# Graph-attention kernel on eight cores: inputs laid out by partition and loaded in halves, the first product's passes reordered, the second graph's norms moved

## The chip, the cores and the metric

The kernel runs on all 8 cores of one Trainium2 chip. Each core works alone on its own share; the cores exchange nothing. Its time is the device time in microseconds (us) of the slowest core.

## What is computed

Sixteen graphs of 512 nodes with 384 features each pass through two residual blocks. The first block holds two layers of graph attention, the second one layer of another kind. All is float32 in and out.

```python
h = relu(layernorm(x))
for l in range(2):                                  # first block
    u_left  = h @ (h @ W_left[l].T).T  / sqrt(384)
    u_right = h @ (h @ W_right[l].T).T / sqrt(384)
    u = u_left * triu(adj) + u_right * swap(triu(adj, 1))
    e = exp(u) * adj
    ctx = e / sum(e) @ (h @ W_lin[l].T + b_lin[l])
    h = relu(layer_norm(ctx, ln_a[l], ln_b[l]))
x = x + h
h = relu(layernorm(x))                              # second block
p = softmax(h @ h.T / sqrt(384)) * adj;  attn = p / sum(p)
ctx = above(attn) @ h_left + diag(attn) * h_self + below(attn) @ h_right
x = x + relu(layernorm(ctx) * gamma + beta)
```

## The kernel before

Each core has two graphs, x = 0 and 1. Rows are tiled in NB = 4 blocks of P = 128 partitions, features in NC = 3 chunks of 128. Six stages s run one after another: stages 0 and 1 are the first layer of graph 0 and 1, stages 2 and 3 the second layer, stages 4 and 5 the last block. Work of neighbouring stages is interleaved.

Products have nearly full float32 precision by splitting: every operand is a high part (rounded to fp32r by ScalarE) and a low part (what is left, a subtraction by VectorE or GpSimd), and a product is three matmuls: high by high, high by low, low by high. They accumulate in four PSUM banks called ring, used in turn in the order of the list JOBS (line 86); the scores have four banks of their own. wait_bank (726) makes TensorE wait until the job four places earlier has been read.

Each engine has its own program with the order written out by hand, tied together by semaphores. What matters here is the start:

- SyncE (SP, 313 to 367) issues nearly all loads on its queue: blocks 0 and 2 of graph 0, then, once block 0 has landed, chunks 0 and 2 of the weight W_lin, its bias, weights 0 and 1, the four blocks of graph 1, the adjacency of graph 0 (one transposed load, four of upper rows), vectors, weight 3. ScalarE issues blocks 1 and 3 on its queue (600), and chunk 1 of W_lin after block 0 has landed (604).
- VectorE measures each block as it lands (first_stats, 1111: one statistics instruction and one aggregation a block), then goes through pre_scale (1101), a chain of ten small dependent instructions (lines 1097, 1060 to 1067, 1099) that gives scale and shift of every row, and normalizes blocks 1 to 3 (pre_norm, 1105); ScalarE normalizes block 0 (597). Chain steps are generators, so that other work can be put between them.
- TensorE first runs WARM_UP = 26 matmuls on constants (980; each is two instructions in the trace, so 52), then transposes(0) (882), then first_values (827), the product of the features with W_lin for four row blocks, then for each stage mix_keys "ml" and "mr" (762), which make the mixed features for the left and the right scores, and the scores themselves.
- GpSimd makes the low parts of the weights (L439 for W_lin, L390 in split_w for the others). It starts when VectorE has normalized block 3 (436).
- ScalarE rounds the high parts of features (612, 615), of weights (498), of values (519) and of mixed features (mixed_hi_of, 507).
- VectorE makes the low parts of the features (1402, 1407) and of the mixed features (mixed_lo_of, 1289, instruction at 1293), adds the bias (values_bias, 1311), completes the adjacency (mirror_adj, 1389) and masks the scores (mask_of, 1322). In its main program first_stats(1), pre_scale and pre_norm of the second graph stand at 1412, ahead of the loop over s, and so ahead of the low parts of "ml" in stage 0.

"ml" of stage 0 takes k outside: all of its three banks are full only at its end. Its banks are those of row blocks 0 to 2 of first_values (freed by values_bias); "mr" takes the bank of row block 3 and then those of the first two "ml" pieces (freed by mixed_lo_of).

## Time and profile before

| | us |
|---|---|
| median of 3 runs | 272.09 |
| shortest, longest run | 272.07, 298.5 |
| the profiled execution | 272.01 |
| its span on core 0, the slowest | 270.5 |
| spans of the eight cores | 269.3 to 270.5 |
| TensorE busy in the span of core 0 | 252.3 |
| VectorE, GpSimd, ScalarE busy | 169.4, 122.3, 110.2 |

How to read it: the profile is one execution, its clock starts at the first instruction of a core. A row of a timeline names the start, how long the engine was at it, the engine, the line of the kernel, what was written from what, and how many instructions of the kind follow each other (xN); in brackets stands how long the engine was idle before and what ended that. Matmuls are pipelined, so each overlaps the next: the distance of the starts is their real price. PE is TensorE, DVE VectorE, ACT ScalarE, POOL GpSimd. A time of a DMA runs from its issue to the landing of its last byte.

### The profile page before, as it was taken

The page shows a single profiled execution, that of the slowest core. Times are in us where ns is not written, and L with a number is a line of the kernel's source. Part 1 is how long each engine was busy: PE and PEld are TensorE (multiplying, and loading weights), DVE is VectorE, ACT ScalarE, POOL GpSimd, SP SyncE. Part 2 cuts the span into 40 slices and gives each one's busy share as a digit, 9 for nine tenths or more (in the row PEclk, how much of TensorE's full clock was granted, in tenths as well). Part 3 has the DMA queues.
Part 4 walks back from the last instruction along what each step waited for, and adds up shares of the span by engine and source line. Part 5 has one row for each costly group of instructions (what it writes and reads, how often), then busy time and mean ns, then how long its engine had stood idle before and what let it go on. Part 6 is the DMA issues. An engine that isn't in the chain of part 4 may idle for free.

```text
span 270.5 us, 4912 instructions; the slowest of 8 cores (269.3 to 270.5 us)
## 1 busy us (share of the span) xinstructions
PE 252.3 (93%) x1438; PEld 236.1 (87%) x1438; DVE 169.4 (63%) x508; ACT 110.2 (41%) x201; POOL 122.3 (45%) x136
## 2 busy tenths in 40 slices
PE   5899999999999999999999999999999999999910
PEld 5788699889999889999898999999998999999910
DVE  1648834145648143749437888937967667855895
ACT  2462325553176522275633218732445654224110
POOL 2197007744069800066540625995319643502470
PEclk9999999999999999999999999999999999999995
DMA  6997005924100300000011000000000000000302
GB/s 147 283 298 225 0 4 99 310 87 122 46 2 0 87 0 2 1 2 1 0 44 47 0 0 2 1 0 2 0 0 6 0 0 2 1 2 0 116 30 87
DMA packets 8697, 13.94 MB, mean 52 GB/s; under 512 B 736, under 2 KB 7136, under 8 KB 8672
## 3 DMA queue, kind: packets, MB, share of 16 engines
q1 hardware_dynamic: 8240, 13.05, 16.7%
q10 hardware_dynamic: 432, 0.59, 0.7%
q8 instruction: 12, 0.20, 0.3%
q14 instruction: 13, 0.11, 0.1%
HBM read 12.06 MB, written 1.57 MB: 50 GB/s over the span
## 4 chain that ended last, share of the span: by engine, by line
PE 82%; DVE 8%; issue 5%; DMA 2%; POOL 1%; DVEq 0%; ACT 0%; ACTq 0%; POOLq 0%
PE ring L716 15%; PE ring L718 15%; PE ring L717 15%; PE score L717 7%; PE score L716 7%; PE score L718 7%; PE ring L897 2%; PE ring L772 2%; PE ring L773 2%; PE ring L776 2%; DMA xres<-in_x 2%; PE ring L790 2%; PE score L975 1%; PE ring L822 1%; POOL w_lo L439 1%
## 5 line engine op out<-in xcount | busy, mean ns | idle before, releaser
L409 POOL TENSOR_TENSOR td<-td,adjt 128x512 f32<-128x512 f32 x13 | 16.6, 1292 | 64.5 <-ACT td L536 64.5
L403 POOL TENSOR_TENSOR d_lo<-td,d_hi 128x512 fp32r<-128x512 f32 (+1 forms) x22 | 30.2, 1393 | 14.9 <-ACT d_hi L565 14.9
L716 PE MATMUL ring<-w_hi,ht_hi 128*128 128x384 f32 x96 | 32.3, 337 | 0.0
L718 PE MATMUL ring<-w_hi,ht_lo 128*128 128x384 f32 x96 | 32.3, 337 | 0.0
L717 PE MATMUL ring<-w_lo,ht_hi 128*128 128x384 f32 x96 | 32.3, 336 | 0.0
L716 PE MATMUL score<-ht_hi,mix 128*128 128x256 f32 (+2 forms) x96 | 31.4, 327 | 0.0
L717 PE MATMUL score<-ht_lo,mix 128*128 128x256 f32 (+2 forms) x96 | 31.1, 324 | 0.0
L718 PE MATMUL score<-ht_hi,mix 128*128 128x256 f32 (+2 forms) x96 | 30.9, 322 | 0.0
L1293 DVE TENSOR_TENSOR mix<-ring,mix 128x512 fp32r<-128x512 f32 x24 | 15.8, 687 | 23.4 <-ACT mix L512 23.2
L716 PE MATMUL ring<-hl_hi,d_hi 128*128 128x386 f32 x84 | 28.6, 341 | 0.0
L718 PE MATMUL ring<-hl_hi,d_lo 128*128 128x386 f32 x84 | 28.5, 340 | 0.0
L717 PE MATMUL ring<-hl_lo,d_hi 128*128 128x386 f32 x84 | 28.5, 339 | 0.0
L390 POOL TENSOR_TENSOR w_lo<-w_stage,w_hi 128x384 fp32r<-128x384 f32 x21 | 21.3, 1045 | 7.7 <-ACT w_hi L498 7.7
L512 ACT ACTIVATE mix<-ring 128x512 fp32r<-128x512 f32 x24 | 13.5, 599 | 24.6 <-PE ring L718 15.7
L565 ACT ACTIVATE d_hi<-td 128x512 fp32r<-128x512 f32 (+1 forms) x24 | 15.7, 667 | 15.6 <-POOL td L409 7.5
L716 PEld LDWEIGHTS score<-ht_hi,mix 128*128 128x128 f32 x96 | 18.0, 188 | 1.2
L717 PEld LDWEIGHTS score<-ht_lo,mix 128*128 128x128 f32 x96 | 18.1, 188 | 1.1
L718 PEld LDWEIGHTS score<-ht_hi,mix 128*128 128x128 f32 x96 | 18.1, 188 | 1.1
L571 ACT ACTIVATE xhat<-ring,small 128x384 f32<-128x384 f32 x16 | 9.3, 581 | 23.3 <-DVE small L1128 23.3
L718 PEld LDWEIGHTS ring<-w_hi,ht_lo 128*128 128x128 f32 x96 | 18.0, 188 | 0.0
L716 PEld LDWEIGHTS ring<-w_hi,ht_hi 128*128 128x128 f32 x96 | 18.0, 188 | 0.0
L717 PEld LDWEIGHTS ring<-w_lo,ht_hi 128*128 128x128 f32 x96 | 18.0, 188 | 0.0
(184 smaller groups left out, 629.5 us busy)
## 6 DMA issues: line engine op xcount, KB each, us to landing
w_stage<-in_w SPq DMA_DIRECT2D x7, 576.0 KB, 4.9
adjt<-in_adjt SPq DMA_DIRECT2D x2, 1024.0 KB, 9.8
xres<-in_x SPq DMA_DIRECT2D x6, 192.0 KB, 9.0
vec<-in_vec SPq DMA_DIRECT2D x1, 960.0 KB, 11.1
out<-xres SPq DMA_DIRECT2D x1, 768.0 KB, 3.8
out<-xres SPq DMA_DIRECT2D x4, 192.0 KB, 1.9
adjt<-in_w SPq DMA_DIRECT2D x1, 576.0 KB, 9.0
vec<-in_vec SPq DMA_DIRECT2D x1, 576.0 KB, 11.9
```

The costliest lines, as they stand in the source:

```text
L390: pool.tensor_tensor(w_lo[:, n % 3, k, :], stage_of(n)[:, k, :], w_hi[:, n % 3, k, :].bitcast(F32), ALU.subtract).then_inc(w_lo_done, 1)
L403: pool.tensor_tensor(d_lo[:, J, 0:w], td[:, J, 0:w], d_hi[:, J, 0:w].bitcast(F32), ALU.subtract).then_inc(weight_lo, 1)
L409: pool.tensor_tensor(td[:, J, 0:S], td[:, J, 0:S], adjt[s % 2][:, J, :], ALU.mult).then_inc(weight_done, 1)
L512: act.activation(hi[:, k, :], bank(name, s, k)[:, :], ACT.Copy).then_inc(mixed_hi, 1)
L565: act.activation(d_hi[:, J, 0:w], td[:, J, 0:w], ACT.Copy).then_inc(weight_hi, 1)
L571: act.activation(rows_of[q][:, b, :], bank("c", q, b)[:, 0:H], ACT.Copy, scale=rden[:, b:b + 1]).then_inc(context_read, 1)
L716: pe.matmul(dst, a[0], b[0], start=start, stop=False)
L717: pe.matmul(dst, a[0], b[1], start=False, stop=False)
L718: return pe.matmul(dst, a[1], b[0], start=False, stop=stop)
L772: pe.matmul(bank(name, s, c)[:, :], w[0], high, start=k == 0, stop=False)
L773: pe.matmul(bank(name, s, c)[:, :], w[1], high, start=False, stop=False)
L1293: dve.tensor_tensor(lo[:, k, :], bank(name, s, k)[:, :], hi[:, k, :].bitcast(F32), ALU.subtract).then_inc(mixed_lo, 1)
```

## The change

The host lays the inputs out anew. x becomes [graph, partition, block, feature], so a partition's rows of blocks 0 and 1 are one run of 3,072 bytes where each row was a run of 1,536 in a place of its own. The weights, the transposed adjacency and the upper adjacency rows are arranged in the same way (runs of 4,608, 8,192 and 5,120 bytes). Graph 0 is loaded in two halves, one on SyncE's queue and one on ScalarE's. The wait for block 0 ahead of the first weights goes. The loads of graph 1 (two halves) are issued ahead of weight 1. The upper adjacency rows are one transfer instead of four. VectorE's first_stats waits for halves.

first_values goes through all four row blocks with high by high, then with the features' low parts, and only then with the weight's low parts. Warm-up goes from 26 to 21. Of the second graph's norms only first_stats(1) stays ahead of the loop; the steps of pre_scale come between the low parts of "mr" in stage 0, and pre_norm(1) after mirror_adj(0).

```diff
-WARM_UP = 26
+WARM_UP = 21
@@ sync: loads
-                sp.dma_start(stage_of(n), w_in[n // 3, n % 3].rearrange("(c p) o -> p c o", p=P)
+                sp.dma_start(stage_of(n), w_in[n // 3, n % 3]
             def load_adj(x):
-                sp.dma_start(adjt[x][:, :, :], adjt_in[x].rearrange("(b p) s -> p b s", p=P)).then_inc(adj_loaded[x], 16)
-                for J in range(NB):
-                    sp.dma_start(adjn[x][:, AT[J]:AT[J + 1]], adj_in[x, J * P:(J + 1) * P, J * P:S]
-                                 ).then_inc(adj_loaded[x], 16)
-
-            def load_x(x, b):
-                sp.dma_start(xres[x][:, b, :], x_in[x, b * P:(b + 1) * P, :]).then_inc(x_loaded[x][b], 16)
+                sp.dma_start(adjt[x][:, :, :], adjt_in[x]).then_inc(adj_loaded[x], 16)
+                sp.dma_start(adjn[x][:, 0:AT[NB]], adj_in[x]).then_inc(adj_loaded[x], 16)
+
+            def load_x(x, half):
+                two = slice(2 * half, 2 * half + 2)
+                sp.dma_start(xres[x][:, two, :], x_in[x, :, two, :]).then_inc(x_loaded[x][half], 16)
...
-            for b in range(0, NB, 2):
-                load_x(0, b)
-            sp.wait_ge(x_loaded[0][0], 16)
+            load_x(0, 0)
             for k in (0, 2):
-                sp.dma_start(stage_of(2)[:, k, :], w_in[0, 2, k * P:(k + 1) * P, :]).then_inc(first_w_loaded[k], 16)
+                sp.dma_start(stage_of(2)[:, k, :], w_in[0, 2, :, k, :]).then_inc(first_w_loaded[k], 16)
             sp.dma_start(vec[:, V_LIN, :], vec_in[:, V_LIN, :]).then_inc(lin_loaded, 16)
             load_w(0)
+            for half in range(2):
+                load_x(1, half)
             load_w(1)
-            for b in range(NB):
-                load_x(1, b)
             load_adj(0)
@@ scalar
-            for b in range(1, NB, 2):
-                act.dma_start(xres[0][:, b, :], x_in[0, b * P:(b + 1) * P, :]).then_inc(x_loaded[0][b], 16)
+            act.dma_start(xres[0][:, 2:NB, :], x_in[0, :, 2:NB, :]).then_inc(x_loaded[0][1], 16)
+            act.dma_start(stage_of(2)[:, 1, :], w_in[0, 2, :, 1, :]).then_inc(first_w_loaded[1], 16)
             act.wait_ge(const_done, 1)
             act.activation(pt[:, 3, 0:P], minus_r[:, :].bitcast(F32), ACT.Copy)
-            act.wait_ge(x_loaded[0][0], 16)
-            act.dma_start(stage_of(2)[:, 1, :], w_in[0, 2, P:2 * P, :]).then_inc(first_w_loaded[1], 16)
@@ tensor: first_values
-                for pair, hi_done, lo_done in (((0, 1), half_hi, half_lo), ((2, 3), ht_hi_done, ht_lo_done)):
+                halves = (((0, 1), half_hi, half_lo), ((2, 3), ht_hi_done, ht_lo_done))
+                for pair, hi_done, _ in halves:
                     for k in range(NC):
                         pe.wait_ge(first_w_hi, k + 1)
                         pe.wait_ge(hi_done, k + 1)
                         for b in pair:
                             pe.matmul(bank("hl", 0, b)[:, 0:H], feat(0, k, b * P, (b + 1) * P)[0], weight(2, k)[0],
                                       start=k == 0, stop=False)
+                for pair, _, lo_done in halves:
+                    for k in range(NC):
+                        pe.wait_ge(lo_done, k + 1)
+                        for b in pair:
+                            pe.matmul(bank("hl", 0, b)[:, 0:H], feat(0, k, b * P, (b + 1) * P)[1], weight(2, k)[0],
+                                      start=False, stop=False)
+                for pair, _, _ in halves:
                     for k in range(NC):
                         pe.wait_ge(first_w_lo, k + 1)
                         for b in pair:
-                            pe.matmul(bank("hl", 0, b)[:, 0:H], feat(0, k, b * P, (b + 1) * P)[0], weight(2, k)[1],
-                                      start=False, stop=False)
-                    for k in range(NC):
-                        pe.wait_ge(lo_done, k + 1)
-                        for b in pair:
-                            m = pe.matmul(bank("hl", 0, b)[:, 0:H], feat(0, k, b * P, (b + 1) * P)[1], weight(2, k)[0],
+                            m = pe.matmul(bank("hl", 0, b)[:, 0:H], feat(0, k, b * P, (b + 1) * P)[0], weight(2, k)[1],
                                           start=False, stop=k == NC - 1)
@@ vector
-                    dve.wait_ge(x_loaded[x][b], 16)
+                    dve.wait_ge(x_loaded[x][b // 2], 16)
...
-            finish(pre_scale(first_stats(1)))
-            pre_norm(1, xfirst1)
+            second = first_stats(1)
...
                 if s == 0:
+                    scaling = pre_scale(second)
+                    for k in range(NC):
+                        mixed_lo_of(s, "mr", [k])
+                        for _ in range(5):
+                            next(scaling, None)
                     mirror_adj(0)
-                mixed_lo_of(s, "mr")
+                    pre_norm(1, xfirst1)
+                else:
+                    mixed_lo_of(s, "mr")
```

## Rows read from the trace of the kernel before

**Rows 1.** The page: its head line and part 1, TensorE's share of the span.
```profile
span 270.5 us, 4912 instructions; the slowest of 8 cores (269.3 to 270.5 us)
...
PE 252.3 (93%) x1438; PEld 236.1 (87%) x1438; DVE 169.4 (63%) x508; ACT 110.2 (41%) x201; POOL 122.3 (45%) x136
```

**Rows 2.** Waits of TensorE over the whole span: total, times, longest us.
```profile
PE score L897 <- DVE xhat L1108: 1.2, 1, 1.2
PE ring L716 <- DVE mix L1293: 0.6, 1, 0.6
PE ring L839 <- POOL w_lo L439: 0.4, 1, 0.4
```

**Rows 3.** Timeline of TensorE, core 0: start, duration, then the instruction.
```profile
11.90 1.58 PE L897 MATMUL score<-ident,xhat 128*128 128x128 f32 x12 [1.16 <-DVE xhat L1108]
...
13.35 1.29 PE L834 MATMUL ring<-w_hi,ht_hi 128*128 128x384 f32 x6
...
17.33 1.22 PE L834 MATMUL ring<-w_hi,ht_hi 128*128 128x384 f32 x6
...
20.48 0.39 PE L772 MATMUL ring<-ht_hi,w_hi 128*128 128x512 f32 x1
...
28.62 0.40 PE L718 MATMUL ring<-ht_hi,w_lo 128*128 128x512 f32 x1
...
29.64 0.48 PE L716 MATMUL ring<-ht_hi,w_hi 128*128 128x512 f32 x1 [0.63 <-DVE mix L1293]
```

**Rows 4.** Timeline of VectorE, core 0, up to the first scale chain.
```profile
3.99 1.02 DVE L1085 BATCH_NORM_STATS2 stats<-xres 128x6 f32<-128x384 f32 x2 [3.99 <-DMA xres<-in_x]
...
7.30 0.56 DVE L1085 BATCH_NORM_STATS2 stats<-xres 128x6 f32<-128x384 f32 x1 [2.21 <-DMA xres<-in_x]
...
8.78 0.17 DVE L1097 TENSOR_SCALAR small<-moments 128x4 f32<-128x4 f32 x1
```

**Rows 5.** Timeline of GpSimd, core 0: the first weight's low parts.
```profile
12.75 2.96 POOL L439 TENSOR_TENSOR w_lo<-td,w_hi 128x384 fp32r<-128x384 f32 x3 [9.83 <-DVE xhat L1108]
```

**Rows 6.** Timeline of VectorE and ScalarE, core 0, from 21 to 39 us.
```profile
21.51 1.01 DVE L1085 BATCH_NORM_STATS2 stats<-xres 128x6 f32<-128x384 f32 x2
...
23.96 1.35 DVE L1097 TENSOR_SCALAR small<-moments 128x4 f32<-128x4 f32 x1
...
26.56 1.58 ACT L512 ACTIVATE mix<-ring 128x512 fp32r<-128x512 f32 x3 [4.34 <-PE ring L776]
...
27.65 1.25 DVE L1108 TENSOR_SCALAR adjn<-xres,moments,small 128x384 f32<-128x384 f32 x3
...
28.82 1.88 DVE L1293 TENSOR_TENSOR mix<-ring,mix 128x512 fp32r<-128x512 f32 x3
...
30.61 0.91 DVE L1393 COPY_PREDICATED adjn<-low,adjt 128x128 f32<-128x128 int32 x4
...
38.41 0.30 DVE L1335 COPY_PREDICATED score<-low,score 128x128 f32<-128x128 int32 x1 [2.87 <-PE score L718]
```

**Rows 7.** Stretches, core 0: busy per engine, clock, DMA share, GB/s last.
```profile
2.00:5.00 3.00, 1.93 (x9) 1.96 (x10) 1.01 (x3) 1.59 (x2) 0.92 (x8) 1.00 0.98 223
...
5.00:6.00 1.00, 1.00 (x7) 1.00 (x7) 0.09 (x2) 0.00 (x0) 0.00 (x0) 1.00 0.45 72
...
6.00:9.00 3.00, 3.00 (x26) 3.00 (x26) 1.52 (x6) 0.85 (x3) 0.00 (x0) 1.00 0.98 313
...
53.00:55.00 2.00, 2.00 (x10) 1.63 (x9) 1.50 (x3) 2.00 (x4) 0.01 (x1) 1.00 0.93 382
```

**Rows 8.** TensorE on core 7 (two rows), then on core 3 (two).
```profile
3.08 8.88 PE L981 MATMUL score<-below,ident 128*128 128x128 f32 x52 [3.08 <-POOL hl_lo L385]
...
11.80 1.36 PE L897 MATMUL score<-ident,xhat 128*128 128x128 f32 x11
...
3.07 7.43 PE L981 MATMUL score<-below,ident 128*128 128x128 f32 x52 [3.07 <-POOL hl_lo L385]
...
11.37 1.58 PE L897 MATMUL score<-ident,xhat 128*128 128x128 f32 x12 [0.87 <-DVE xhat L1108]
```

More of the change, by code:

```diff
@@ L188, in gnn_kernel @@
         w_loaded = [sem(f"w_loaded{q}") for q in range(4)]
-        x_loaded = [[sem(f"x_loaded{x}_{b}") for b in range(NB)] for x in range(2)]
+        x_loaded = [[sem(f"x_loaded{x}_{half}") for half in range(2)] for x in range(2)]
         adj_loaded = [sem(f"adj_loaded{x}") for x in range(2)]
@@ L1389, in mirror_adj @@
             def mirror_adj(x):
-                dve.wait_ge(adj_loaded[x], 16 * (1 + NB))
+                dve.wait_ge(adj_loaded[x], 16 * 2)
                 for J in range(NB):
@@ L1524 @@
         L0_gnn_W_left[1], L0_gnn_W_right[1], L0_gnn_W_lin[1],
-        L1_gnn_W_left, L1_gnn_W_right, L1_gnn_W_self)]).reshape(3, 3, H, H))
+        L1_gnn_W_left, L1_gnn_W_right, L1_gnn_W_self)]).reshape(3, 3, NC, P, H).transpose(0, 1, 3, 2, 4))
     vec = np.stack([np.asarray(v) for v in (
@@ L1533 @@
                        np.asarray(L0_gnn_ln_b[0]).reshape(NC, P)]).transpose(2, 0, 1))
-    arrays = {"x": np.asarray(x), "adj": np.asarray(adj), "adjt": np.swapaxes(np.asarray(adj), 1, 2)}
+    rows = np.asarray(x).reshape(B, NB, P, H).transpose(0, 2, 1, 3)
+    adjacency = np.asarray(adj)
+    uppers = np.concatenate([adjacency[:, J * P:(J + 1) * P, J * P:S] for J in range(NB)], axis=2)
+    turned_adj = np.swapaxes(adjacency, 1, 2).reshape(B, NB, P, S).transpose(0, 2, 1, 3)
+    arrays = {"x": rows, "adj": uppers, "adjt": turned_adj}
     per_core = [{**{f"in_{n}": f(a[c * BC:(c + 1) * BC]) for n, a in arrays.items()},
```

## The prediction

> **What bounds the kernel now.** I read the page first: TensorE is busy in 93% of the span, and the eight cores' spans lie within 1.2 us of each other, the longest, core 0's, at 270.5 us [rows 1]. So the question is only where TensorE stands still, and the second view is the list of what it waited for. Beside the start-up it is nearly empty: 1.2 us for the normalized rows, 0.6 us for a low half of a mixed feature, 0.4 us for a low half of a weight [rows 2]. All three lie in the first 30 us, and the change works on all three. From 30 us on TensorE runs without a wait until the last blocks, and every later load and product is released by earlier products, so what is won ahead of 30 us should move the whole rest forward one for one.
>
> Third, TensorE's timeline in that stretch [rows 3]. Twelve transposes start at 11.90, first_values at 13.35, mix_keys(0, "ml") at 20.48. "ml" is 27 matmuls, and nine more make the first piece of "mr", whose last one starts at 28.62: 35 intervals in 8.14 us, 0.233 us each, without a gap. The next matmul starts at 29.64, 1.02 us later.
>
> Fourth, what sets 11.90 is VectorE [rows 4]: blocks 0 and 1 are measured at 3.99, then it waits 2.21 us for block 2, measures blocks 2 and 3 from 7.30, and the scale chain starts at 8.78, 1.48 us after block 2 landed. From there to the transposes lie 3.12 us of dependent small steps that the change leaves alone.
>
> **Part 1: the low weight passes last.** first_values has 36 matmuls of 384 columns. From 17.33 to 20.48 the last 18 of them run without a gap [rows 3], so 3.15 / 18 = 0.175 us each and 36 x 0.175 = 6.30 us. It took 20.48 - 13.35 = 7.13. The 0.83 us between them is the wait for GpSimd, whose three subtractions run from 12.75 to 15.71 [rows 5], because they start only when VectorE has written the normalized rows. In the new order 24 matmuls (4.2 us) that don't read w_lo stand ahead of the first that does: that one comes at 13.35 + 4.20 = 17.55, 1.8 us after the last piece is ready. The work is the same 36 matmuls. Gain 0.83 us. If the cover went (GpSimd 1.8 us later against TensorE) the wait would come back. What now comes closer together: all four banks are full only near the end, and mix_keys reuses the banks of blocks 0 to 2. Block 0 is full 8 matmuls (1.4 us) ahead of the end, and VectorE's bias additions take about half a microsecond each, like its other passes over 384 columns (1.01 us for two) [rows 6], so the third is done about 0.65 us into "ml", which asks for it 0.93 us in. It fits, by 0.3 us; I take no wait, with 0.3 us as the bound above.
>
> **Part 2: the second graph's norms move.** Before "ml" is rounded, VectorE measures four blocks (21.51) and then goes through the scale chain and three normalizations; the chain's first step alone takes 1.35 us where the same step took 0.17 at 8.78. So VectorE gets to the low halves of "ml" at 28.82 [rows 4, 6], although ScalarE could have given it the first high half by about 27.1 (it starts on three at 26.56 and takes 1.58 us). The second matrix "mr" needs the bank of the first "ml" low half, and that is the gap at 29.64. After the change only the measuring stays ahead of "ml" (it ends by 23.96), so the low halves follow ScalarE at once. The gap 29.64 - 28.62 - 0.23 = 0.79 us goes. The moved chain is ten steps; five follow each of the first two low halves of "mr". Behind the slow first one nine steps fill 25.31 to 27.65, 0.26 us each, so five are 1.3 us, and with a low half of 0.63 us (1.88 / 3) this is 1.93 us in the 2.10 us (9 x 0.233) that TensorE takes for a piece. That just fits, and nothing on TensorE waits for those low halves before edge_right. Last come mirror_adj (0.91 us) and pre_norm (1.25 us) behind the third low half: 2.16 us, where VectorE now stands idle 2.87 us before the first mask [rows 6]. I take the full 0.79 us. If the chain's first step took 1.35 us in its new place too, the mask would start about half a microsecond late, which TensorE would not feel at once. Lower bound of the gain: 0.4 us.
>
> **Part 3: x in two halves.** This is the open term. The same 768 KB are loaded; half 0 (blocks 0, 1) on SP's queue, half 1 on ScalarE's, and the first weights no longer wait for x but stand behind it. VectorE loses the early start: it can measure nothing before a whole half is there. Four blocks in a row take 2.45 us from the first to the scale chain (21.51 to 23.96) [rows 6], two take 1.48 us. With T0 and T1 for the landings, the chain starts at the later of T0 + 2.45 and T1 + 1.48, against 8.78 now. So the change gains only if T0 is under 6.33 and T1 under 7.30.
>
> When do they land? From 2 to 5 us the queues move 223 GB/s, or 669 of the 786 thousand bytes of x; then the rate falls to 72 GB/s for a microsecond, and it is 313 GB/s once the weights flow [rows 7]. So x was nearly all there at 5.0, and VectorE still waited until 7.30 for stragglers, a few slow packets. Early bound: 786 kB at 300 GB/s from 2 us on is 4.6, and with 0.4 us to report, my estimate, 5.0 for both: chain at 7.45, gain 1.33 us. Late bound: the stragglers come as now and hold both halves until 7.30: chain at 9.75, loss 0.97 us. I take T0 5.7 and T1 6.0, a little nearer to the early end: one transfer per queue has no change-over between transfers, there are half as many packets, and the vectors' runs of 7,680 bytes moved at 382 GB/s between 53 and 55 us [rows 7]; but a straggler of a microsecond would cost the whole half. Chain at 8.15, gain 0.63 us.
>
> That the longer run as such helps is not sure. The Trainium skill ("DMA: Bandwidth & Descriptors", Specifications) puts the least transfer for line rate at 512 bytes, and 1,536 is above that already; by that rule part 3 brings no shorter transfer and would be the late case, a sum 1.60 us worse than mine. The 382 against 313 GB/s speaks against it, though other cores were then loading too.
>
> **Part 4: five warm-up matmuls fewer.** These are ten of the 52 (two per call). At the pace of the transposes ((13.35 - 11.90)/12 = 0.12 us) that is 1.2 us. On core 0 they cost nothing, as 1.16 us lay idle behind them [rows 3]. On core 7 the warm-up lasts 8.88 us and the transposes follow at 11.80 without a gap [rows 8]: there the warm-up is the limit, and without the cut part 3 could bring nothing. With it such a core may start at 10.6, so the gain of part 3 is capped at about 1.3 us.
>
> **Other loads.** The first weights are issued at once instead of after block 0; w 1 now comes behind x 1 (768 KB, 2.5 us at 313 GB/s), but its low part is first used by "mr" at 26.8 (20.48 + 27 x 0.233), and GpSimd comes to it only after two weights of 2.96 us from 12.75 on, at 18.7. Adjacency in one issue instead of four: needed from 30 us on, landed before. All at nothing.
>
> **Sum.** 0.83 + 0.79 + 0.63 = 2.25 us. The span of 270.5 becomes 268.25; the profiled execution took 272.01, 1.5 more than its span, and agrees with the median of 272.09. Forecast 272.01 - 2.25 = 269.8 us.
>
> **Rivals.**
> (a) The stragglers stay: both halves land at 7.0 to 7.3. For it: now too x is all but there at 5.0 and waits 2.3 us. Against: fewer packets and change-overs. Part 3 costs 0.7 to 1.0 us: 272.01 - 1.62 + 0.85 = 271.2. Here the layout does not do what it says. 30%.
> (b) x lands by 5.0: sum 2.9 us, 269.1, capped by cores like 7. 20%.
> (c) A new wait in place of the old: "ml" waits for the third bias, or "mr" for a low half. Half of parts 1 and 2 goes: 270.6. 6%.
> (d) Slower than before: the clock. Core 3's warm-up ends at 10.50 and its transposes start at 11.37, 0.87 idle [rows 8]; 1.2 us shorter, and with x no earlier, the gap is 2.1 us, longer than any in these rows. If TensorE falls from 2.4 to 1.2 GHz there, what it costs can be read from the start: 52 matmuls at 0.12 are 6.2 us, but took 7.43 on core 3 and 8.88 on core 7, so 1.2 to 2.7 us on the core hit. It decides if it costs more than the sum of 2.25. Price 2.7 with x at the late end: 272.01 - 0.77 + 2.7 = 273.9; 272.5 with my x. Against: 1.16 us idle did no harm on core 0. The Trainium skill ("TensorE: Matmul & The Clock Gate", Part 1) has the slow state as the default that activity lifts and idleness brings back, which is this rival's mechanism. 4%.
> My forecast: 40%.
>
> **How the numbers follow.** The likeliest gives 269.8. The range from (b) with 0.2 us more, 268.9, to (a) with 0.2 us more, 271.4, leaves out (d) and the tails, under 2 in 10. A measurement of this kernel can tell about 2% (5.4 us) from no change. No case brings 5.4 us: all waits listed above and the 2.3 us of stragglers together are under that. Faster by over 2%: 1%; within 2%: 98%; slower: 1%.
>
> **What would show it.** Part 1: no gap among 36 matmuls of first_values, about 6.3 us from the first to "ml". Part 2: low halves of "ml" directly behind ScalarE, no wait of TensorE at "mr", the chain's steps at 0.27 us between the low halves of "mr". Part 3: VectorE's first measurement at 5.7 rather than 3.99, the scale chain at 8.15; above 8.78 is (a), at 7.5 is (b). Part 4: transposes with an idle 0.5 to 2 us ahead of them and at 0.12 us each; 0.2 us each would be (d). I am wrong if the gain of parts 1 and 2 turns up as a wait of the same length further down, or if x lands outside 5.0 to 7.3.

## Result and profile after

| | before | after |
|---|---|---|
| median of 12 runs, us | 272.14 | 273.24 |
| shortest run | 271.65 | 272.79 |
| ratio after / before | | 1.0049 [1.0031, 1.0067] |
| the profiled execution | 272.01 | 272.79 |
| spans of its cores | 269.3 to 270.5 | 267.4 to 271.2 |

Ratios here are of mean times, medians are of all runs; ratios, and the counts of cores below, leave out the executions in which the cores of a die all ran slower (one of the kernel before, at 298.5 us, and one each of e2, e6, e9 and e10, at 290 to 302 us).

The changed kernel is half a per cent slower: less than 2%, but outside the predicted range, and on the other side of zero. The first view to read is not the page but the spans of all cores, because they have come apart.

Changed kernel, every core: span and mean granted clock of TensorE.
```profile
core 0: 268.8 us, clock 0.981
core 1: 268.0 us, clock 0.985
core 2: 267.4 us, clock 0.985
core 3: 269.6 us, clock 0.984
core 4: 267.5 us, clock 0.984
core 5: 271.2 us, clock 0.977
core 6: 267.8 us, clock 0.985
core 7: 271.1 us, clock 0.978
```
Five cores are quicker than the quickest was before (269.3), by up to 1.9 us, and core 3 lies at 269.6; two are slower than the slowest was (270.5), and exactly these two show a lower clock, 0.977 and 0.978. This is no accident of one execution. In the changed kernel 27 of 96 cores (12 runs of 8) have a mean clock of 0.979 or less, at least one in every run; of the kernel before, timed beside the experiments below, not one of 584 has. (The counts are lower bounds: core 7 of the profiled execution of e2, below, lost 1.7 us to a low clock and still shows 0.980.) As the slowest core is the metric, the question splits in two: did the cores with a whole clock gain what was forecast, and what happened on the others?

**A quick core: parts 1 and 2.** Changed kernel, core 0, TensorE's waits (total, times, longest us), to be held against [rows 2]; then its timeline, against [rows 3].
```profile
PE score L979 <- POOL hl_lo L382: 3.1, 1, 3.1
PE score L895 <- DVE xhat L1106: 1.4, 1, 1.4
PE ring L785 <- DVE ht_lo L1275: 0.2, 1, 0.2
```
```profile
12.28 1.58 PE L895 MATMUL score<-ident,xhat 128*128 128x128 f32 x12 [1.37 <-DVE xhat L1106]
13.72 2.33 PE L830 MATMUL ring<-w_hi,ht_hi 128*128 128x384 f32 x12
15.89 2.26 PE L836 MATMUL ring<-w_hi,ht_lo 128*128 128x384 f32 x12
17.98 2.25 PE L842 MATMUL ring<-w_lo,ht_hi 128*128 128x384 f32 x12
20.08 0.39 PE L767 MATMUL ring<-ht_hi,w_hi 128*128 128x512 f32 x1
...
28.18 0.39 PE L713 MATMUL ring<-ht_hi,w_lo 128*128 128x512 f32 x1
28.41 0.39 PE L711 MATMUL ring<-ht_hi,w_hi 128*128 128x512 f32 x1
```
The waits for the weight's low part and for the mixed features' low half are gone from the list. first_values takes 20.08 - 13.72 = 6.36 us without a bracket (6.30 forecast, 7.13 before), and the step from the last matmul of the first "mr" piece (28.18) to the next (28.41) is 0.23 us where it was 1.02.

The same core, VectorE, against [rows 6].
```profile
26.82 1.89 DVE L1291 TENSOR_TENSOR mix<-ring,mix 128x512 fp32r<-128x512 f32 x3 [3.58 <-ACT mix L509]
...
30.27 0.17 DVE L1095 TENSOR_SCALAR small<-moments 128x4 f32<-128x4 f32 x1
...
33.12 0.16 DVE L1097 SCALAR_TENSOR_TENSOR small<-moments,small 128x4 f32<-128x4 f32 x1
...
34.15 0.90 DVE L1391 COPY_PREDICATED adjn<-low,adjt 128x128 f32<-128x128 int32 x4
35.15 1.26 DVE L1106 TENSOR_SCALAR adjn<-xres,moments,small 128x384 f32<-128x384 f32 x3
37.10 0.30 DVE L1333 COPY_PREDICATED score<-low,score 128x128 f32<-128x128 int32 x1 [0.69 <-PE score L713]
```
The low halves of "ml" now start at 26.82, 0.7 us behind ScalarE's first; the ten moved steps lie between 30.27 and 33.3, 0.27 us apart, the first one 0.17 us long and not 1.35; the moved normalizations end with 0.69 us to spare ahead of the mask.

From the start of the transposes to this matmul it took 29.64 - 11.90 = 17.74 us before and takes 28.41 - 12.28 = 16.13 now: 1.61 us less, where parts 1 and 2 were to give 1.62.

A yardstick makes the cores comparable: span minus the start of the transposes. Before, it was 258.2 us on six cores and 258.6 on two, core 0 among them. Now it is 256.5 or 256.6 on the six cores that kept the clock, 2.1 us less on core 0. The half microsecond beyond the 1.61 comes between 170 and 207 us; it was not forecast, and parts 1 and 2 alone (e3 and e6 below) don't show it: their cores lie at 256.7 to 257.3. Where it comes from stays open.

**A slow core: the data.** Changed kernel, core 5, VectorE, against [rows 4]: start, duration, in brackets the idle time before and its releaser.
```profile
7.80 1.02 DVE L1083 BATCH_NORM_STATS2 stats<-xres 128x6 f32<-128x384 f32 x2 [7.80 <-DMA xres<-in_x]
...
10.26 0.17 DVE L1095 TENSOR_SCALAR small<-moments 128x4 f32<-128x4 f32 x1
```
The first measurement starts at 7.80 us (forecast 5.7) and the scale chain 2.46 us behind it, as worked out. Over the eight cores the first measurement starts at 6.68, 5.81, 5.36, 7.55, 5.40, 7.80, 5.63 and 7.57: the forecast holds on four, and three cores lie beyond the late bound of 7.3.

**A slow core: the clock.** The same core, TensorE's timeline, and then two stretches of it (engines' busy times, then the granted clock, DMA share and GB/s).
```profile
3.07 6.47 PE L979 MATMUL score<-below,ident 128*128 128x128 f32 x42 [3.07 <-POOL hl_lo L382]
13.38 2.79 PE L895 MATMUL score<-ident,xhat 128*128 128x128 f32 x12 [3.85 <-DVE xhat L1106]
15.83 2.67 PE L830 MATMUL ring<-w_hi,ht_hi 128*128 128x384 f32 x12
18.34 2.26 PE L836 MATMUL ring<-w_hi,ht_lo 128*128 128x384 f32 x12
```
```profile
13.00:15.00 2.00, 1.61 (x8) 1.65 (x9) 1.02 (x3) 0.87 (x2) 0.77 (x1) 0.53 1.01 312
...
17.00:20.00 3.00, 3.00 (x19) 3.00 (x18) 0.91 (x3) 2.22 (x2) 1.96 (x3) 1.00 0.94 333
```
The warm-up ends at 9.54, the transposes start at 13.38: 3.85 us idle. Then the granted clock is 0.53, half of 2.4 GHz for nearly all of the stretch, and the twelve transposes take 2.45 us to the next start where core 0 took 1.44; the first part of first_values takes 2.51 where it took 2.17. That is 1.35 us together. The yardstick says the same: 257.8 and 257.9 us on cores 5 and 7, against 256.5. By 17 us the clock is back at 1.00.

So core 5 lost 2.1 us through x (transposes at 13.38, forecast 11.27) and 1.35 us through the clock, and won back the half microsecond of above: 2.95, which is 271.2 less the forecast span of 268.25. This profiled execution was the quickest of the twelve, at 272.79; the median lies 0.45 us above it.

### The profile page after: what moved, and what is told of

Its sections match the earlier page's. It is cut to its first block, busy times and chain, and to the rows that moved or that the text cites. A ratio compares the mean times of both kernels' runs of the same rounds, so it can differ in the third digit from the quotient of the medians.

```text
span 271.2 us, 4880 instructions; the slowest of 8 cores (267.4 to 271.2 us)
## 1 busy us (share of the span) xinstructions
PE 251.5 (93%) x1428; PEld 236.4 (87%) x1428; DVE 168.0 (62%) x508; ACT 110.6 (41%) x201; POOL 122.1 (45%) x136
## 4 chain that ended last, share of the span: by engine, by line
PE 86%; DVE 5%; issue 4%; DMA 2%; DVEq 0%; ACT 0%; ACTq 0%
PE ring L713 15%; PE ring L711 15%; PE ring L712 15%; PE score L712 7%; PE score L711 7%; PE score L713 7%; PE ring L767 3%; PE ring L768 3%; PE ring L771 3%; DMA xres<-in_x 2%; PE ring L895 2%; PE ring L785 1%; PE score L973 1%; PE score L895 1%; PE ring L830 1%
```

## The experiments

Thirteen kernels were timed, in four groups, each beside the kernel before on the same chip (its median was 271.8 to 272.0); across groups the ratios are to be compared. "Latest start" is that of the transposes on the latest core of the profiled execution; "lost" counts cores with a mean clock of 0.979 or less. "Halves" and "blocks" stand for the transfers of x; where nothing else is said, a kernel has the new layout and the new order of work.

| | x of graph 0 | weights behind x | warm-up | latest start | lost | us | ratio to before |
|---|---|---|---|---|---|---|---|
| before | 4 blocks | held for block 0 | 26 | 11.90 | 0/584 | | 1 |
| after | 2 halves | at once | 21 | 13.38 | 27/96 | 273.24 | 1.0049 |
| e1 | 2 halves | at once | 26 | 13.52 | 11/40 | 272.96 | 1.0036 [1.0024, 1.0048] |
| e7 | 2 halves | at once | 34 | 13.69 | 0/88 | 271.66 | 0.9995 [0.9986, 1.0003] |
| e4, old computing | 2 halves | at once | 26 | 13.27 | 18/48 | 274.01 | 1.0072 [1.0059, 1.0085] |
| e2 | 2 halves | held for half 0 | 21 | 12.00 | 12/88 | 272.51 | 1.0017 [0.9996, 1.0038] |
| e5 | 2 halves | held for half 0 | 26 | 12.43 | 2/64 | 270.76 | 0.9971 [0.9956, 0.9985] |
| e13 | 2 halves | held for both | 21 | 11.67 | 12/80 | 272.14 | 1.0006 [0.9985, 1.0028] |
| e3, old layout | 4 blocks | held for block 0 | 26 | 11.92 | 0/40 | 270.31 | 0.9941 [0.9928, 0.9954] |
| e6, old layout | 4 blocks | held for block 0 | 21 | 11.72 | 0/40 | 270.10 | 0.9935 [0.9922, 0.9948] |
| e8 | 4 blocks | held for block 0 | 26 | 11.86 | 0/40 | 270.16 | 0.9936 [0.9924, 0.9948] |
| e9 | 4 blocks | at once | 26 | 11.71 | 0/40 | 270.00 | 0.9934 [0.9921, 0.9947] |
| e10 | 4 blocks | held for block 0 | 22 | 11.53 | 3/88 | 270.25 | 0.9953 [0.9936, 0.9969] |
| e11 | 4 blocks | held for block 0 | 17 | 11.54 | 11/96 | 271.44 | 0.9980 [0.9965, 0.9995] |
| e12 | 4 blocks, all awaited | at once | 26 | 13.01 | 10/40 | 273.12 | 1.0043 [1.0030, 1.0056] |

e14, which shows the landings alone, is told at the end.

### First four: which part loses, and does the short warm-up do it?

**e1**: the changed kernel with the old warm-up.
```diff
-WARM_UP = 21
+WARM_UP = 26
```


> The changed kernel with the warm-up back at 26 matmuls. Theory A (two causes: x lands late on one core of each pair, and on such a core the warm-up is over 3.5 us before the transposes, so that TensorE has gone back to 1.2 GHz): the late landings stay (first measurement up to 7.8 us), but no core runs the twelve transposes in 2.7 us, all in 1.6; core 5 of the changed kernel lost 1.0 us there and 0.34 us in the twelve matmuls behind, so the time falls from 273.2 to about 271.8, and no core's span stays above 270.5. Theory B (the clock is a bystander, the late data alone cost the time): 273.2 as before.

Measured 272.96 us: hardly better. Core 0 of this run, TensorE:
```profile
3.07 8.02 PE L979 MATMUL score<-below,ident 128*128 128x128 f32 x52 [3.07 <-POOL hl_lo L382]
13.52 2.47 PE L895 MATMUL score<-ident,xhat 128*128 128x128 f32 x12 [2.42 <-DVE xhat L1106]
```
With five matmuls more the engine is still idle for 2.42 us, since x arrives at 7.92 on this core, and the clock falls as before. The time is that of theory B, but not its reason: theory A was wrong only in that five matmuls would keep the clock. They are not the root.

**e2**: the changed kernel with the first weights held back until half 0 has landed.
```diff
             load_x(0, 0)
+            sp.wait_ge(x_loaded[0][0], 16)
             for k in (0, 2):
@@ scalar
-            act.dma_start(stage_of(2)[:, 1, :], w_in[0, 2, :, 1, :]).then_inc(first_w_loaded[1], 16)
             act.wait_ge(const_done, 1)
             act.activation(pt[:, 3, 0:P], minus_r[:, :].bitcast(F32), ACT.Copy)
+            act.wait_ge(x_loaded[0][0], 16)
+            act.dma_start(stage_of(2)[:, 1, :], w_in[0, 2, :, 1, :]).then_inc(first_w_loaded[1], 16)
```


> The changed kernel with the wait restored: the first weights are issued, on both queues, only when half 0 of x has landed; warm-up 21. Theory A (the weights of the core that starts first take the bandwidth from the other core's x): the spread of 5.4 to 7.8 us in the first measurement closes, all cores at or under 6.3 us, no slow transposes, time about 270.3. Theory C (a half is held up by its own slow packets, whatever else flows): landings on some cores still at 7 us and more, time 271.5 to 273.

x now lands by 6.41 us on all eight cores of the profiled execution, and its latest transposes start at 12.00. That is theory A's landing but for 0.1 us. But this execution was the quickest of the runs, and 12 of 88 cores still lose the clock: the median is 272.51, which is theory C's time.

**e3**: the kernel before with parts 1 and 2 alone (the new first_values; the second graph's norms moved); loads, layout and warm-up as before.
```diff
@@ the whole new first_values, as in the change, and
-            finish(pre_scale(first_stats(1)))
-            pre_norm(1, xfirst1)
+            second = first_stats(1)
...
                 if s == 0:
+                    scaling = pre_scale(second)
...
+                    pre_norm(1, xfirst1)
```

> The kernel before with only the reordered first product and the moved norms (parts 1 and 2); loads, layout and warm-up as before. By the sum of parts 1 and 2, 0.83 + 0.79: 1.62 us under the kernel before, 270.5. If a part of this comes back as another wait further down: 271 and more.

270.31 us, 1.72 less than the 272.03 beside it, against 1.62 forecast for parts 1 and 2. No core lost the clock. **e4** is the other half: the changed kernel with these edits taken back and
```diff
-WARM_UP = 21
+WARM_UP = 26
```

> The kernel before with only the new layout and loads (halves, no wait ahead of the weights), warm-up 26. Theory A: the slowest core starts its transposes up to 1.5 us later than before (13.4 against 11.9), and with the long warm-up the clock holds: 273.4, against 272.1 before. If the layout and the halves are neutral and only the short warm-up hurts: 272.1.

274.01 us, 1.98 more than before: the whole loss comes from the loads. Theory A had 273.4 with a clock that holds; with 26 matmuls it fell all the same, on 18 of 48 cores.

### Second four: the clock and x taken apart

**e5**: e2 with a warm-up of 26. **e6**: e3 with a warm-up of 21. **e7**: the changed kernel with 34. **e8**: the changed kernel's layout and computing, with x in four transfers a graph, graph 0 and the first weights issued as before (graph 1 stays ahead of weight 1) and a warm-up of 26.
```diff
@@ e5, against e2
-WARM_UP = 21
+WARM_UP = 26
@@ e6, against e3
-WARM_UP = 26
+WARM_UP = 21
@@ e7, against the changed kernel
-WARM_UP = 21
+WARM_UP = 34
@@ e8, against the changed kernel
-                sp.dma_start(xres[x][:, two, :], x_in[x, :, two, :]).then_inc(x_loaded[x][half], 16)
+                sp.dma_start(xres[x][:, b, :], x_in[x, :, b, :]).then_inc(x_loaded[x][b], 16)
@@
             load_x(0, 0)
+            load_x(0, 2)
+            sp.wait_ge(x_loaded[0][0], 16)
@@ scalar
-            act.dma_start(xres[0][:, 2:NB, :], x_in[0, :, 2:NB, :]).then_inc(x_loaded[0][1], 16)
+            for b in range(1, NB, 2):
+                act.dma_start(xres[0][:, b, :], x_in[0, :, b, :]).then_inc(x_loaded[0][b], 16)
... (chunk 1 of W_lin after a wait for block 0; VectorE and graph 1 by block)
```


> The changed kernel with the first weights held back until half 0 of x has landed, and with the 26 warm-up matmuls of before. Theory A (the loss is late x plus the clock that falls in the idle stretch between warm-up and transposes): x lands by 6.4 us on every core, as in the gated run with 21; the warm-up now ends at 10.5 to 11.9 us and the transposes start at 11.0 to 12.0, so no core is idle for more than about 1.4 us between them, TensorE keeps 2.4 GHz on all cores (transposes 1.58 us everywhere), no core's span is above 269.0, and the time is 270.0 to 270.6 in every run. Rival B (the gated kernel's long cores have another cause than the short warm-up, say the later weights): one or more cores stay at spans of 270 to 272, 271.3 to 272.5.

270.76 us. Against e2 the ratio falls by 0.0046, 1.3 us, for five warm-up matmuls: there the short warm-up does cost. Two cores of 64 still lost the clock, so "every run under 270.6" missed; on core 2 half 0 came only at 6.83.

> The kernel before with the two moves of work (low weight passes last, second graph's norms moved), its old loads, and only the warm-up shortened from 26 to 21. Theory A (a gap of about 2 us or more after the warm-up puts TensorE back to 1.2 GHz): x is as before, so the transposes start at 11.4 to 11.9 us; the warm-up ends about 1.1 us sooner, 9.4 to 10.8, gaps of 0.8 to 2.2 us; the cores with the longest gaps lose the clock in some runs, 270.3 to 272.0, above the 270.31 of the same kernel with 26. Rival B (the short warm-up costs nothing while x is on time): 270.3, all transposes 1.58 us.

270.10 us and no lost core of 40: rival B. While x is on time, the cut of the warm-up costs nothing that these few runs show (e10 below, with 22, lost 3 cores of 88). The idle stretches here were up to 1.8 us (core 6: 9.46 to 11.28), less than the 2.2 I feared.

> The changed kernel with nothing but the warm-up lengthened from 21 to 34, so that it ends at about 12.3 to 13.8 us, behind or just ahead of even the late cores' normalized rows (13.1 to 13.4). Theory A (two costs, late x and the clock it lets fall): the clock holds on every core (transposes 1.58 us), the slowest core starts its transposes at 13.4 to 13.9, 2.2 to 2.7 us later than a core whose span is 267.5, so spans up to 270.3 and a time of 271.3 to 272.0; that leaves late x as a loss of about 1.2 us against the kernel with the computing moves alone, and the clock as the rest. Rival B (the clock falls for another reason than idleness): transposes still at 2.5 us on the late cores, 273 or more.

271.66 us and no lost core in eleven runs. Core 5, TensorE, then VectorE:
```profile
3.07 9.70 PE L979 MATMUL score<-below,ident 128*128 128x128 f32 x68 [3.07 <-POOL hl_lo L382]
12.81 1.58 PE L895 MATMUL score<-ident,xhat 128*128 128x128 f32 x12
```
```profile
7.21 1.02 DVE L1083 BATCH_NORM_STATS2 stats<-xres 128x6 f32<-128x384 f32 x2 [7.21 <-DMA xres<-in_x]
```
x is late here too (7.21 us on this core; 7.00 to 7.92 on the late cores of e1), the bracket ahead of the transposes is gone, and they take 1.58 us. Against the changed kernel, with late x left in place, the clock alone is worth at least 0.0054 of the time, 1.5 us ("at least", since core 1 of this run was held by the long warm-up until 13.69). What remains against e9, 0.0061 or 1.7 us, is late x and that hold.

> The changed kernel's layout of all inputs and its moves of work, but x in four transfers by block (0 and 2 on SyncE's queue, 1 and 3 on ScalarE's), the first weights after block 0 as in the kernel before, and a warm-up of 26. Theory A (the halves and the missing wait do the harm, not the layout): VectorE starts measuring at 3.9 to 4.9 us and the scale chain at 8.0 to 8.8, as in the kernel with the computing moves alone; 270.1 to 270.5. Rival B (the new layout itself makes x late, rows of 1,536 bytes now lying 6,144 apart): scale chain after 9, 271 or more. Rival C (the larger packets of weights that follow help or harm by half a microsecond): 269.8 or 270.8 with x as before.

270.16 us: theory A. The same bytes in the same new layout, cut in four transfers, cost nothing. It is not the layout, nor the other loads that were moved. What it leaves open, the longer pieces of the halves, e12 takes up.

### Halves or the missing wait?

**e9** is e8 without the two waits for block 0, **e10** is e8 with a warm-up of 22, **e11** with 17. **e12** is e9 with VectorE kept waiting:
```diff
@@ e9, against e8
-            sp.wait_ge(x_loaded[0][0], 16)
@@ scalar
-            act.wait_ge(x_loaded[0][0], 16)
@@ e10 (e11: 17), against e8
-WARM_UP = 26
+WARM_UP = 22
@@ e12, against e9
                 for b in range(NB):
+                    if x == 0 and b == 0:
+                        for c in (1, 2, 3):
+                            dve.wait_ge(x_loaded[x][c], 16)
                     dve.wait_ge(x_loaded[x][b], 16)
```


> The kernel with x in four blocks in the new layout (270.16), with nothing changed but that the first weights no longer wait for block 0 on either queue. Theory A (the missing wait is the main harm: weights of a core and its neighbour take bandwidth from x): on the cores whose data starts late block 2 and 3 land about 1 to 2 us later, scale chain at 9.0 to 10.2 us instead of at most 8.25, some core loses the clock behind the warm-up, 271.5 to 272.9. Rival B (the halves as such did the harm, the missing wait little): scale chain at most 8.8, 270.1 to 270.7.

My theory of the missing wait fell: 270.00 us, no lost core, the scale chain at 8.59 at the latest. Weights sent directly behind four blocks do no harm. Hence the test of the halves as such, with the transfers untouched:

> The kernel with x in four blocks and ungated weights (270.00), its transfers untouched; only VectorE now waits for all four blocks before it measures the first, as two halves that land together would make it. Theory G (the halves do harm because no measuring hides behind the transfer): the last block lands at 6.6 to 7.1 us as before this edit, so the scale chain starts 2.45 us behind that instead of 1.48, at 9.0 to 9.6 on the slower cores, transposes at 12.2 to 12.8; 1.0 us longer as a delay, 271.0 to 271.5, up to 272.5 where a core also loses the clock in its idle stretch. Rival H (the 3,072-byte transfers themselves are what is late, the waiting costs little): scale chain at 8.8 at most, 270.0 to 270.5.

273.12 us: by the ratios 0.0109, 3.0 us, lost by that edit alone, as slow as the changed kernel. The two kernels' late cores show how, in the same columns as above. First e9, VectorE and TensorE of core 7:
```profile
4.53 1.02 DVE L1084 BATCH_NORM_STATS2 stats<-xres 128x6 f32<-128x384 f32 x2 [4.53 <-DMA xres<-in_x]
...
7.11 0.56 DVE L1084 BATCH_NORM_STATS2 stats<-xres 128x6 f32<-128x384 f32 x1 [1.48 <-DMA xres<-in_x]
...
8.59 0.17 DVE L1096 TENSOR_SCALAR small<-moments 128x4 f32<-128x4 f32 x1
```
```profile
11.71 1.58 PE L896 MATMUL score<-ident,xhat 128*128 128x128 f32 x12 [1.25 <-DVE xhat L1107]
```
Then e12, VectorE and TensorE of core 2:
```profile
7.22 1.02 DVE L1084 BATCH_NORM_STATS2 stats<-xres 128x6 f32<-128x384 f32 x2 [7.22 <-DMA xres<-in_x]
...
9.69 0.17 DVE L1096 TENSOR_SCALAR small<-moments 128x4 f32<-128x4 f32 x1
```
```profile
12.82 2.72 PE L896 MATMUL score<-ident,xhat 128*128 128x128 f32 x12 [2.27 <-DVE xhat L1107]
```
VectorE has what it waits for at 7.11 and 7.22. With blocks, two of four measurements are done by then and 1.48 us are left; when nothing may start before the last byte, 2.47 are left. That is 1.0 us, TensorE is idle for 2.27 us instead of 1.25, and the clock falls. The spans of these two cores are 268.4 and 271.2. Of the 2.8 us between them the later start is 1.1, and the clock 1.3 (the yardstick is 258.4 on this core and 257.0 to 257.2 on the other seven, which kept it).

The rest is neither. In e9 the yardstick was 256.4 to 256.7. Near the end of e12 one instruction of VectorE takes 1.2 us on every core, after 0.3 us of idle time, where it took 0.62 in e9 (core 7 of e9, core 2 of e12):
```profile
256.94 0.62 DVE L1149 SCALAR_TENSOR_TENSOR adjt<-adjt,moments,vec 128x384 f32<-128x384 f32 x1
259.80 1.19 DVE L1152 SCALAR_TENSOR_TENSOR adjt<-adjt,moments,vec 128x384 f32<-128x384 f32 x1 [0.31 <-DVE small L1227]
```
An instruction shortly after it is shorter in turn, and the last of VectorE comes 0.5 us later behind TensorE's last matmul. The edit puts three waits into VectorE's program and has this side effect; why is not shown. So the waiting for x as such is worth about 2.5 of the 3.0 us. The expectation had the mechanism but a price of 1.0 to 1.5 us; I had put the clock down as an extra and it came in every run (10 of 40 cores).

> The kernel with x in four blocks and the first weights behind block 0, warm-up 22 instead of 26. Three of its cores had their transposes directly behind the warm-up, with the scale chain done earlier; with 8 instructions of about 0.11 us less they start up to 0.8 us sooner. Theory A (gaps under about 1.7 us cost nothing): all transposes at 10.3 to 11.5 us and 1.58 us long, slowest span 268.2 to 268.4, 269.8 to 270.1. Rival B (the slowest core is one that was not held by the warm-up): 270.1 to 270.2, no change.

> The same kernel with a warm-up of 17: it ends at about 8.6 to 9.9 us, while x and the scale chain stay on time (7.1 to 8.3), so the gaps ahead of the transposes are 1.0 to 2.7 us. Theory A (idleness of about 2 us or more puts TensorE back to 1.2 GHz, also when x is on time): some cores with transposes of 2.4 to 2.8 us and spans 1.2 to 2.0 us longer, 271.0 to 272.0. Rival B (what hurt was late x alone, and the slow transposes only went with it): 269.8 to 270.2, all transposes 1.58 us.

e10 made the starts earlier (11.53 at the latest, one core at 9.86) but 3 of 88 cores lost the clock: a median of 270.25, nothing gained. Theory A, gaps under 1.7 us at no cost, missed. e11 lost it on 11 of 96 cores with x on time: 271.44, theory A by its result. Its core 0 shows where the idle time came from:
```profile
3.07 6.90 PE L982 MATMUL score<-below,ident 128*128 128x128 f32 x34 [3.07 <-POOL hl_lo L383]
10.42 0.52 PE L898 MATMUL score<-ident,xhat 128*128 128x128 f32 x3 [0.45 <-DVE xhat L1109]
12.44 2.11 PE L898 MATMUL score<-ident,xhat 128*128 128x128 f32 x9 [1.50 <-ACT xhat L595]
```
It is not one long stretch, as I had expected: 0.45 us, three transposes, and 1.50 us in which ScalarE's block is missing. ScalarE rounds three weight chunks ahead of it, and the third landed only at 11.17. Holding weights back for x thus has a price of its own once x is early (in e9, which does not hold them, no core waited for ScalarE's block).

### What makes a half late?

**e13**: the changed kernel with both queues waiting for both halves ahead of the first weights. **e14**: the same, but waiting until VectorE has normalized its first block, so that on no core a weight moves while x does.
```diff
@@ e13, against e2; in the same way on ScalarE's queue
             sp.wait_ge(x_loaded[0][0], 16)
+            sp.wait_ge(x_loaded[0][1], 16)
@@ e14, in place of both, on both queues
+            sp.wait_ge(xhat_ready_dve, 1)
```

> The changed kernel (halves, warm-up 21) with both queues holding the weights back until both halves of the core's own x have landed, so a core's x never shares the queues with its own weights. Theory O (the weights behind x on the same queues delay it): first measurement at 5.4 to 5.8 us on all cores. Theory N (the neighbour's weights also count): the cores whose data starts late, about 2.5 us, still measure up to 1 us later, 6.1 to 6.9, since their neighbour, done at about 5, has begun on its weights. Time 271 to 272.5 by either, as gaps of about 2 us are left behind the short warm-up.

> The changed kernel with all weights issued only after VectorE has normalized its first block (about 11 us), so that on no core any weight moves while any core loads x. The time is not the point (the first product starts 2 to 3 us late, 274 to 277). Theory N: with x alone on all eight cores the late cores close up, first measurement at 5.3 to 6.2 us everywhere. Theory O too. If instead some core still measures at 6.8 or later, the lateness lies in the transfers of x alone (memory shared by the eight cores), and no order of issue cures it.

In e13 all eight cores measured at 5.61 to 6.08 us, against 5.36 to 7.80 in the changed kernel. That lies between the theories (O said 5.8 at most, N 6.1 to 6.9 on the late cores), nearer to O. The time stayed at 272.14: the warm-up of 21 left 2.19 us idle on core 0, and 12 of 80 cores lost the clock; the two runs in which no core did took 270.44 and 270.52. What is held back costs something too: on core 1 TensorE waited 0.55 us for the bias additions ahead of "ml". But in e14, with no weights under way anywhere, the eight cores measured at 5.42 to 6.96, the two latest at 6.88 and 6.96 (277.78 us, as its product had to wait for weights). So own weights are not all of it, and one profile of each is too little to divide the rest. It stays open why one half of x sometimes takes two microseconds longer on one core than on another.

## Why the prediction was wrong

- **Part 1** (0.83 us) and **part 2** (0.79 us) came as worked out on core 0, from whose rows they were read: 6.36 us for first_values, no wait at "mr", chain steps of 0.27 us, 1.61 us together; e3 gives 1.72 us for both. On five other cores the wait at "mr" was only 0.4 us and not 0.63, so they had less to win.
- **Part 3** is the step that failed first. The equation was right (chain at T0 + 2.45; measured 7.80 + 2.46), the value was not: T0 5.7 with a gain of 0.63 us. Half the cores had it; but the slowest core decides, and it had 7.80. I read one core's landing [rows 4] and treated T0 as one number, where eight are drawn and the latest counts. The right question was the worst core's, and for it the row of before gave the answer: block 2 at 7.30. Rival (a), stragglers as now, with its late bound of 7.30 and a loss of 0.97 us, was the case on the slow cores, which even went past it; e12, with x in blocks and only VectorE's waiting changed, shows the step: 2.47 us behind the last byte in place of 1.48. The early bound of 5.0 was met on no core (the first is 5.36); the 0.4 us of reporting in it stands in no row. Nor does any row show that single slow packets, the "stragglers", hold x up: that was a guess, and no run here tests it.
- **Part 4**, five matmuls "cost nothing", holds only with x on time (e6). With x in halves and held weights the same five are worth 1.3 us (e2 against e5), and with x in blocks four of them let 3 cores of 88 lose the clock (e10).
- **Rival (d)**, the clock, got 4% and was the event. Its mechanism was right; that its late-end time (273.9) lies near the 273.24 measured is partly luck. It had 2.7 us for the clock, which cost 1.35, and 0.85 us for late x, which cost 1.48 against before (13.38 and 11.90). The mistake was to give (a) and (d) separate chances: late x is itself what stretches the idle time. Given (a), with 30%, (d) was the likely sequel. "1.16 us idle did no harm on core 0" spoke for that length only, while by my own terms it was 3.0 us on core 3 with x at the late bound: 0.87 [rows 8], 1.2 for the cut, 0.97 for x.
- **Parts 1 and 2 took away the cover of the clock.** In e4, which keeps the old order of passes, core 0 lost the clock and core 7 did not, with transposes at 12.67 and 12.68. Core 0 reaches "ml" 0.73 us later, but its span is only 0.2 us longer (271.1 and 270.9). By the yardstick the three cores of e4 with the lower clock lie at 258.3 to 258.8, the other five at 257.8 to 258.2: a price of 0.3 to 0.8 us against their mean of 258.05. In the changed kernel and e1 the same fall costs 1.3 to 1.5. The two waits of the old order give part of a slow start back, and the rows of e4 show how much: core 7 waits 0.39 us for GpSimd's low part and 0.63 us at "mr", core 0 not at all and 0.18. Those are 0.84 us in favour of the core that started slowly; without the waits the fall shows in full. No step of mine asked what those waits had been covering.
- That is why the effects of e3 and e4 don't add up: 272.03 - 1.72 + 1.98 = 272.3, and e1, which has both, takes 273.0.
- **Longer runs** brought no earlier landing on the slow cores. e12, with 1,536-byte runs all awaited, measures first at 6.1 to 7.4 us, e1, with 3,072-byte runs, at 5.7 to 7.9, and their ratios are 1.0043 (0.5 us of it the side effect told above) and 1.0036. The 382 GB/s that I held against it came from another stretch. The rule cited from the Trainium skill ("DMA: Bandwidth & Descriptors", Specifications), by which 1,536 bytes are above the least size for line rate already, was the better guide. The Trainium skill's "Perfetto Trace Analysis" (DMA Optimizations) offers both larger transfers for bandwidth and splitting so that some start sooner; e12 against e9 says that here the second was worth about 2.5 us.

## What to carry to other kernels

Cut a load so that its consumer can work on the first piece while the last is under way; what counts is what is left to do after the last byte on the slowest core (here 1.5 against 2.5 us), and landings vary by more than 2 us among cores. If TensorE then stands idle longer, ask in the same breath what its clock does: in e12 a delay of 1.1 us became 2.4. A wait that you remove may have been hiding another cost, so test parts together as well as alone: the version to keep is parts 1 and 2 with x in blocks (e3, e6, e8, e9: 270.0 to 270.3, 0.6 to 0.7% under the kernel before), and the four can't be told from one another.

## What the hardware showed that I had not expected

- The fall of TensorE's clock is not a function of one idle stretch in these rows. In one execution (e2) cores 1 and 7 both stood idle for 1.98 us ahead of the transposes; core 1 then took 7.82 us for transposes and first_values, core 7 took 9.53. Elsewhere, idle for 1.85 us (e5, core 2), 2.27 (e12, core 2), 2.42 (e1, core 0) and 3.85 us (after, core 5) the clock was lost; after 2.66 us (changed kernel, core 3, transposes 1.59 us) and 2.75 us (e11, core 6, 1.59 us) it was kept. In the changed kernel cores 3 and 7 start their transposes at 13.13 and 13.16, and their spans are 269.6 and 271.1.
- The granted clock does not show everything: on core 5 the warm-up's instructions from 3 to 6 us follow each other every 0.21 us, those from 6 to 9 us every 0.11, and both stretches are listed at 1.00. In the transposes of the same core it is 0.53. The distance of the starts is the safer reading.
- Two neighbouring cores do not get x at the same pace: from 2 to 5 us core 4 moved 292 GB/s and core 5 188, and in each pair of the changed kernel (0 and 1, 2 and 3, 4 and 5, 6 and 7) one core measured 0.9 to 2.4 us later than the other.
